# Late negated maxima of four heads turned by one transpose into eight rows, against one-hot rows in the key stack

## What was changed

`TOP`, the number of rows ahead of the products in both stacks, goes from 2 to 8. The two parts of four heads are turned together into eight rows (row 4r + h is part r of head h), and ScalarE copies all eight rows into the query columns of each of the four heads. The key stack of head j has ones in rows j and 4 + j and zeros in the other six, so that each head picks its own two rows. These one-hot rows are made once: VectorE sums an 8 x 8 identity into 8 x 4 and spreads it over 8 x 1024 bf16, and one transfer brings it into `Ks` for both halves and all head groups; the two transfers of ones from DRAM are gone. The step `hr` stands in the order table early, behind the second `lx`.

```diff
-TOP = 2
+TOP = 2 * G
@@ order table
-ls 0, fx, ls 1, p1 0, lx 0, p1 1, wqs, xt 0 0, fill 7 7, lx 1, xc 0 0, xt 1 1, kz1 2, ...
+ls 0, fx, ls 1, p1 0, lx 0, p1 1, wqs, xt 0 0, fill 7 7, lx 1, hr, xc 0 0, xt 1 1, kz1 2, ...
@@ buffers
+        pairmask = sb("pairmask", [TOP, G])
+        headrow = sb("headrow", [TOP, G, W], BF16)
@@ SyncE
-                for at, row, n in ((SLOPES, 0, PARTS), (0, MAXROW - SLOT_ROWS, TOP)):
+                for at, row, n in ((SLOPES, 0, PARTS), (0, PARTS, TOP)):
                     sp.dma_start(Qs[at:at + n], q_fixed[row:row + n]).then_inc(s_qfixed, 16)
                 for b in range(HALVES):
-                    for at, row, n in ((SLOPES, 0, PARTS), (0, MAXROW - SLOT_ROWS, TOP)):
-                        sp.dma_start(Ks[at:at + n, b], k_fixed[row:row + n, :, columns(half_tiles(b))])\
-                            .then_inc(s_kfixed, 16)
+                    sp.dma_start(Ks[SLOPES:SLOPES + PARTS, b], k_fixed[0:PARTS, :, columns(half_tiles(b))])\
+                        .then_inc(s_kfixed, 16)
...
+            def head_rows():
+                sp.wait_ge(s_headrow, 1)
+                sp.dma_start(Ks[0:TOP].rearrange("p b (g j) s -> p (b g) (j s)", j=G),
+                             headrow[:].rearrange("p j s -> p (j s)").unsqueeze(1).to_broadcast([TOP, HALVES * NG, G * W]))\
+                    .then_inc(s_kfixed, 16)
@@ ScalarE, copy_negmax
                 act.copy(Qs[0:TOP, G * h:G * h + G, lt * P:(lt + 1) * P],
-                         ps[k].bitcast(BF16)[0:TOP, 0:S].rearrange("p (h s) -> p h s", s=P)).then_inc(s_nmT, 1)
+                         ps[k].bitcast(BF16)[0:TOP, 0:P].unsqueeze(1).to_broadcast([TOP, G, P])).then_inc(s_nmT, 1)
@@ VectorE
+            def head_row():
+                link(dve.tensor_reduce(pairmask[:], ident[0:TOP, 0:TOP].rearrange("p (r j) -> p j r", j=G), AX.X, ALU.add))
+                dve.tensor_copy(headrow[:], pairmask[:].unsqueeze(2).to_broadcast([TOP, G, W])).then_inc(s_headrow, 1)
@@ TensorE, max_scores
-                    pe.wait_ge(s_kfixed, 64)
+                    pe.wait_ge(s_kfixed, 48)
@@ TensorE, negmax
-                for h in range(G):
-                    ins = pe.transpose(to[0:TOP, h * P:(h + 1) * P], nmp[g][:, :, h], identb[:])
-                ins.then_inc(s_nmTp, 1)
+                pe.transpose(to[0:TOP, 0:P], nmp[g][:].rearrange("p r h -> p (r h)"), identb[:]).then_inc(s_nmTp, 1)
```

More of the change, by code:

```diff
@@ L98 @@
 ORDER_TABLE = """
-ls 0, fx, ls 1, p1 0, lx 0, p1 1, wqs, xt 0 0, fill 7 7, lx 1, xc 0 0, xt 1 1, kz1 2, xc 1 1, qproj 0 3, kz 0 2,
+ls 0, fx, ls 1, p1 0, lx 0, p1 1, wqs, xt 0 0, fill 7 7, lx 1, hr, xc 0 0, xt 1 1, kz1 2, xc 1 1, qproj 0 3, kz 0 2,
 qproj 1 4, q0c 3, kz 1 2, kproj 0 6, qpart 0 4, kproj 1 7, kza 6, qwrite 0, qrest 0 4, mx0 0 0 1 2 3, kpart 0 0 6,
@@ L290, in decoder_block @@
         s_headmask = sem("s_headmask")
+        s_headrow = sem("s_headrow")
         s_wq = sem("s_wq")
@@ L465, in rank_picks @@
                     sp.dma_start(picks_sb[VW * i:VW * i + PARTS * E], picks[:, i:E:NG]).then_inc(s_rankpicks, 16)
-            play({"pk": rank_picks, "fx": fixed_rows_in, "kwrite": write_k, "qwrite": write_q, "kread": read_k, "qread": read_q})
+            play({"pk": rank_picks, "fx": fixed_rows_in, "hr": head_rows, "kwrite": write_k, "qwrite": write_q, "kread": read_k, "qread": read_q})
             sp.wait_ge(s_result, E)
@@ L937, in probs @@
                 dve.tensor_tensor(parts[2], strips(rest), parts[1], ALU.subtract).then_inc(s_prparts, 1)
-            play({"ls": first_statistics, "lx": first_norm, "sx": second_norm, "mx_": third_norm, "wqs": scale_queries, "kz": first_keys, "mr0": first_maxima, "np0": first_negmax, "mr_": maxima, "nmp": negmax, "on": output, "sum": add_residual,
+            play({"ls": first_statistics, "lx": first_norm, "sx": second_norm, "mx_": third_norm, "wqs": scale_queries, "hr": head_row, "kz": first_keys, "mr0": first_maxima, "np0": first_negmax, "mr_": maxima, "nmp": negmax, "on": output, "sum": add_residual,
                   "cmr": cross_maxima, "cnp": cross_negmax, "con": cross_output, "mr1": hidden_mlp, "ms": add_mlp, "gz": gate,
```

## What the kernel has to compute

```python
scores = jnp.einsum('bhqd,bhkd->bhqk', q, k) * scale
scores = scores - slopes * rel
scores = jnp.where(causal_mask, jnp.finfo(scores.dtype).min, scores)
weights = jax.nn.softmax(scores, axis=-1)
out = jnp.einsum('bhqk,bhkd->bhqd', weights, v)
```

## The kernel as it stood

| what | value |
|---|---|
| median of 3 runs | 124.23 us (124.16 to 124.66) |
| profiled execution: span of the slowest core, first to last instruction | 122.3 us |
| spans of the 8 cores | 120.0 to 122.3 us |
| TensorE (PE) busy | 114.5 us, 94% |
| VectorE (DVE) busy | 73.8 us, 60% |
| ScalarE (ACT) busy | 62.2 us, 51% |
| GpSimd (POOL) busy | 38.2 us, 31% |
| mean granted TensorE clock, core 0 | 0.986 |

### Its profile

One profiled execution on the slowest core, in us unless ns is written; L12 is line 12 of the kernel. 1 busy time (PEld: TensorE's weight loads), 2 busy tenths in 40 slices (PEclk: granted clock), 3 DMA queues, 4 the chain that ended last, 5 costly groups with the idle time before them and its releaser, 6 DMA issues.

```text
span 122.3 us, 3851 instructions; the slowest of 8 cores (120.0 to 122.3 us)
## 1 busy us (share of the span) xinstructions
PE 114.5 (94%) x1515; PEld 88.3 (72%) x1515; DVE 73.8 (60%) x233; ACT 62.2 (51%) x138; POOL 38.2 (31%) x77
## 2 busy tenths in 40 slices
PE   5999899899989999999999999999999997599992
PEld 4787688658657766567666777757888977488991
DVE  5752743567849889978879114281147628482961
ACT  0427726535438668689756666825452224711310
POOL 6950173312641926630420743000002391000000
PEclk9999999999999999999999999999999999859999
DMA  1627331565269750655410000000000000000000
GB/s 34 137 83 155 100 88 39 98 188 160 89 170 256 240 155 27 142 204 176 110 63 5 5 0 5 0 5 0 0 8 3 0 0 0 5 0 0 0 0 21
DMA packets 5829, 8.48 MB, mean 69 GB/s; under 512 B 1183, under 2 KB 3727, under 8 KB 5807
## 3 DMA queue, kind: packets, MB, share of 16 engines
q0 software_dynamic: 1360, 4.48, 12.4%
q1 hardware_dynamic: 4002, 3.41, 11.0%
q10 hardware_dynamic: 450, 0.35, 1.4%
HBM read 7.58 MB, written 0.66 MB: 67 GB/s over the span
## 4 chain that ended last, share of the span: by engine, by line
PE 88%; DVE 5%; issue 4%; ACT 1%
PE bank L983 16%; PE bank L1176 7%; PE bank L1347 6%; PE bank L987 6%; PE bank L1158 6%; PE bank L1339 5%; PE bank L1247 4%; PE bank L1263 3%; PE bank L1135 3%; PE bank L1225 3%; PE bank L1049 3%; PE bank L1099 3%; PE bank L1081 2%; PE bank L1148 2%; PE bank L1138 2%
## 5 line engine op out<-in xcount | busy, mean ns | idle before, releaser
L983 PE MATMUL bank<-idle 128*128 128x256 bf16 x152 | 25.7, 300 | 1.3 <-DVE idle L767 1.3
L816 DVE TENSOR_REDUCE nmax<-bank 128x1 f32<-128x384 f32 (+1 forms) x32 | 19.2, 619 | 5.3 <-PE bank L1140 5.1
L983 PEld LDWEIGHTS bank<-idle 128*128 128x128 bf16 x152 | 15.3, 109 | 5.8 <-issue 1.4
L656 ACT ACTIVATE prob<-bank 128x512 f32<-128x512 f32 x28 | 16.3, 597 | 4.7 <-PE bank L1158 4.5
L551 POOL TENSOR_TENSOR rstd<-veps,neghalf 128x2 f32<-128x2 f32 (+1 forms) x8 | 5.5, 689 | 24.0 <-DVE veps L760 23.9
L801 DVE TENSOR_REDUCE nmax<-bank 128x4 f32<-128x1024 f32 (+1 forms) x8 | 7.3, 953 | 7.9 <-PE bank L1057 7.9
L546 POOL TENSOR_SCALAR_AFFINE_SELECT prob<-prob 128x512 f32<-128x512 f32 x8 | 5.1, 639 | 18.6 <-ACT prob L656 18.6
L694 ACT ACTIVATE prob<-bank 77x512 f32<-77x512 f32 x16 | 8.7, 594 | 4.0 <-PE bank L1251 4.0
L1158 PE MATMUL bank<-Qs,Ks 77*128 77x128 bf16 x112 | 10.4, 219 | 0.0
L1339 PE MATMUL bank<-xownT,mw_sb 128*128 128x128 f32 x64 | 9.3, 298 | 0.2 <-issue 0.2
L1176 PE MATMUL bank<-prob,Vs 128*32 128x128 f32 x224 | 9.3, 279 | 0.0
(11 more groups left out here) (169 smaller groups left out, 230.3 us busy)
## 6 DMA issues: line engine op xcount, KB each, us to landing
mw_sb<-in_mw POOLq DMA_DIRECT2D x8, 512.0 KB, 5.3
Ks<-k_scr SPq DMA_DIRECT2D x8, 144.0 KB
Qs<-q_scr SPq DMA_DIRECT2D x4, 144.0 KB
late_sb<-in_late SPq DMA_DIRECT2D x1, 390.0 KB, 4.9
k_scr<-kparts SPq DMA_DIRECT2D x6, 64.0 KB, 2.0
x_sb<-in_x SPq DMA_DIRECT2D x2, 128.0 KB, 3.4
before_sb<-in_before POOLq DMA_DIRECT2D x1, 256.0 KB, 4.0
q_scr<-qparts SPq DMA_DIRECT2D x3, 64.0 KB, 3.0
```

Source lines behind the costliest of these rows:

```text
L656: act.activation(prob[n % PRB][:, i * S:(i + 1) * S], ps[k][:], ACT.Exp).then_inc(s_exp, 1)
L816: dve.tensor_reduce(nmax[n - NG][:, i:i + 1], ps[k][:, 0:key_blocks(n) * P], AX.X, ALU.max, negate=True)\
L983: pe.matmul(bank[:, 0:W], idle[:, 0:P], idle[:, 0:W], start=True, stop=True)
```

## On the chip

Faster: a run takes 0.78% less time than it did.

| | kernel before | kernel after |
|---|---|---|
| median | 124.25 us (124.16 to 124.66) | 123.50 us (122.92 to 123.74) |
| ratio, 95% interval | | 0.9922 (0.9893 to 0.9951) |
| span of the profiled execution, slowest core | 122.3 us | 121.8 us |
| TensorE busy, matmuls | 114.5 us, 1515 | 113.3 us, 1491 |
| VectorE busy | 73.8 us | 74.1 us |

The change made the kernel 0.8% faster (0.5 to 1.1%), 0.75 us by the medians and 0.97 us by the ratio. The 24 matmuls that are gone are the 8 x 3 transposes.

A forecast was written before the change was run, and what follows sets the result against it. The prediction took TensorE to bound the kernel from 33 to 61 us and counted only the surviving transpose saving: 124.23 - 0.8 = 123.4 us, range 122.7 to 124.5.

The forecast's parts named there:

- TensorE bounds the stage, and 3 x 57 ns x 8 = 1.37 us leave it: Late steps, 33 to 61 us: TensorE bounds the kernel; three of four transposes go, eight times, 1.37 us less.
- Half to two thirds survives, about 0.8 us: Late steps: ScalarE waited for transposes in only six of eight cases, so about 0.8 of 1.37 us is gained.
- Nothing comes back in the stage: Late steps: score matmuls over 83 rows cost the same as over 77; ScalarE's copy stays near 0.57 us.
- The constant rows cost nothing: Early: VectorE's sum and copy, 1.3 us, fall into its 1.08 us gap; masked keys 0.3 us late; nothing counted.
- The strongest rival: Early: constant rows take longer, first maxima start 1.5 us late, half won back: 124.9 us; no separate chance given.

## Looking back

### Why the prediction was right, and which of its terms were off

**The main cause.** The kernel is faster because TensorE issues 24 transposes fewer in a stretch of 32 us that its own stream paces. On a core that never waits for the stack transfers, the distance from the first late transpose to the last late scores went from 32.55 to 31.45 us. With nothing but the transposes reduced, and the two rows of ones left as they were, it was 31.43 us and the kernel's ratio 0.993; with all of the change but four transposes again, it was 32.58 us and the gain was gone.

**TensorE bounds the stage, and 3 x 57 ns x 8 = 1.37 us leave it: right, with the spacing 2 ns too large.** The transposes of a group start 55 ns apart, so 24 x 55 ns = 1.32 us left the stream. On the chain of waits six of the eight groups went from 0.31 to 0.15 us, and the other two from 0.26 us. Twelve 110 ns matmuls on zeros taken from the same stretch of the kernel before, with the transposes left alone, gave 1.32 us, all of their time. The Trainium skill, page "TensorE: Matmul & The Clock Gate", section "Wait — 56ns, not 53.3ns?", has a warm matmul start N / 2.4 GHz plus about 2.5 ns after the one before, 55.8 ns for N = 128. The trace agrees: 55 ns between transposes.

**"Half to two thirds survives, about 0.8 us": the direction right, the size too small.** The prediction took it as a sign that ScalarE would be late in return that it waited for the transposes in only six of eight steps. 1.10 of the 1.32 us survived, over four fifths. Two waits of TensorE took the rest, and one of them is not for ScalarE.

The first is for VectorE. A matmul that forms scores by query goes into the bank from which VectorE reduced the maxima of the scores before. These rows follow one bank in the kernel before, core 1 (start us, us, what, idle before): the matmul that fills it, the reduction, and the weight load of the next matmul that fills it.

```profile
44.12 0.39 PE L1135 MATMUL bank<-Ks,Qs 77*128 77x512 bf16 x1
44.60 0.69 DVE L816 TENSOR_REDUCE nmax<-bank 128x1 f32<-128x512 f32 x1 [0.26 <-PE bank L1140]
45.41 0.10 PEld L1135 LDWEIGHTS bank<-Ks,Qs 77*128 77x128 bf16 x1
```

and after, core 0:

```profile
43.65 0.39 PE L1149 MATMUL bank<-Ks,Qs 83*128 83x512 bf16 x1
44.13 0.69 DVE L830 TENSOR_REDUCE nmax<-bank 128x1 f32<-128x512 f32 x1 [0.26 <-PE bank L1154]
44.94 0.10 PEld L1149 LDWEIGHTS bank<-Ks,Qs 83*128 83x128 bf16 x1 [0.22 <-issue]
```

The way from the first row to the third took 1.29 us in both (45.41 - 44.12 and 44.94 - 43.65), and in both the weight load starts 0.12 us after the end of the reduction. The row with 0.22 us of idle time names no releaser, but in the record of this matmul the semaphore that came last is the one of this reduction. One group of transposes lies on TensorE inside this stretch, so the 0.17 us of its three transposes gave nothing there. Laying the two streams side by side, 0.06 us of it came back by 47.5 us: 0.11 us are lost.

The second is for ScalarE's copy of the turned maxima. In the weight loads, before, core 1:

```profile
56.55 0.45 PEld L1158 LDWEIGHTS bank<-Qs,Ks 77*128 77x128 bf16 x8 [0.18 <-ACT Qs L649]
```

and after, core 0:

```profile
55.63 0.45 PEld L1170 LDWEIGHTS bank<-Qs,Ks 83*128 83x128 bf16 x8 [0.29 <-ACT Qs L658]
```

It grew from 0.18 to 0.29 us. 1.32 - 0.11 - 0.11 = 1.10 us. The step that failed is the reasoning from ScalarE's waits. An engine that doesn't wait at one point may have slack at the next, and what counts is where TensorE itself already waits, or nearly waits, for any engine. It did so at two of eight groups, once for ScalarE and once for VectorE, whose wait the prediction didn't have.

**A shorter way for the maxima was not in the sum, and the runs show none of its own.** With three transposes put back behind the one that signals ScalarE, the distance was 32.13 us, 0.42 us less than before. But there two of the four transposes start together, and the stream is 8 x 0.05 us shorter than before. That is all of the 0.42 us, so no separate gain of the earlier signal shows.

**Nothing comes back in the stage: right.** 83 rows of contraction took 219 ns like 77, and the copy 571 ns against 575. The same page of the Trainium skill, section "Step-by-step: what each phase is for", has the time of a weight load go by its columns and not by its rows. The trace agrees: the score matmuls' weight loads of 128 columns took 98 ns with 77 rows and 98 ns with 83.

**The constant rows cost nothing: right in the outcome, off in two sizes.** They were put at 1.3 us of VectorE and at 0.3 us of delay for the masked keys. They took 0.86 us (sum 0.14 us, copy 0.68 us), fitted into the gap of 1.08 us, and the masked keys started at 9.26 us against 9.27. The copy of 1,024 elements from SBUF took 0.68 us, while the reduction, by which it had been priced, took 1.23 us for its piece of 1,024 elements from PSUM. The Trainium skill, page "VectorE: DVE Perf Modes", section "Mode 2×_2P — use both read ports for one tensor", says that a copy of one tensor within SBUF can use both read ports and PSUM has only one for VectorE; that fits these two numbers. But the two instructions differ in operation as well as in source, and no run here changes the source alone.

**The strongest rival (the constant rows delay the first maxima by 1.5 us, 124.9 us): did not happen.** The first maxima started at 12.90 us against 12.91.

**What the time shows of it.** The medians differ by 0.75 us, and the interval of the ratio, 0.6 to 1.3 us, holds both the predicted 0.8 and the 1.10 us of the stage. That the forecast of the time was so close is partly luck: the time is that of the slowest core, and which core that is depends on waits that the prediction didn't look at. From the first late maxima to the last late scores, cores of the kernel before lost up to 0.87 us to late stack transfers, 3 of 8 cores over 0.3 us; after it was up to 1.29 us and 4 of 8 cores. The slowest core of after, core 1, in TensorE's timeline:

```profile
31.69 0.27 PE L1152 MATMUL bank<-Ks,Qs 83*128 83x256 bf16 x1 [0.62 <-DMA Qs<-q_scr]
...
35.01 0.27 PE L1152 MATMUL bank<-Ks,Qs 83*128 83x256 bf16 x1 [0.55 <-DMA Qs<-q_scr]
```

Such waits don't take the new rows: with only the transposes reduced one core lost 1.36 us, and with only twelve matmuls on zeros taken out one lost 1.17 us, and both kernels have the two rows of ones as before. With one profiled execution for each kernel, a small effect of the larger constant transfer on these landings can't be ruled out.

### What to carry to other kernels

A transpose of two columns (218 ns) and one of eight (219 ns) took the same time here, both with 128 columns streaming, so four of two cost four times one of eight. If the consumer can tell the rows apart by a constant one-hot factor in the other operand, and the contraction has free rows, pack them into one. To price such a saving, look at every removed piece for a wait of the pacing engine close behind it, for whichever engine: here two of eight pieces had one, each kept back 0.11 us, and 1.10 of 1.32 us was gained. And check in the trace that an instruction added to keep a stream's length does keep it.

### What the runs showed of the hardware that was not expected

The end of the kernel has two lengths, whatever the change. From the last late scores to the last matmul, cores with a mean granted clock of 1.000 took 51.1 us (one of them 51.3) and cores with 0.986 took 52.6 to 52.9 us, in the kernel before, after, and in all four experiments. These are the busy times by stretch of the kernel before (us, stretch's length, PE, PEld, DVE, ACT and POOL busy, granted clock, DMA share, GB/s), first core 0 with a mean clock of 0.986:

```profile
103.00:106.00 3.00, 0.98 (x11) 0.79 (x10) 2.21 (x15) 2.42 (x5) 0.00 (x0) 1.00 0.00 0
106.00:110.00 4.00, 4.00 (x24) 3.34 (x23) 2.44 (x7) 1.31 (x3) 0.00 (x0) 0.57 0.02 4
```

and core 1 with 1.000:

```profile
103.00:106.00 3.00, 1.52 (x16) 1.25 (x16) 1.52 (x11) 2.42 (x6) 0.00 (x0) 1.00 0.02 5
106.00:110.00 4.00, 4.00 (x40) 3.75 (x36) 2.77 (x8) 1.20 (x2) 0.00 (x0) 1.00 0.00 0
```

TensorE is busy for only 0.98 of 3.00 us on core 0 while it waits for the expert probabilities, and then runs mostly at the lower level of 1.2 GHz (0.57 of full speed) for the next 4 us: 24 matmuls there against 40 on core 1, which had waited a little less and kept 2.4 GHz. These 1.5 us are more than the whole effect of the change, so cores are to be compared with cores of the same clock.
